# A decoder layer on one core: gate and up products 0 and 1 of tile 0 issued ahead of the mixing products w and k

### What is the reference?

```python
x = x + attn(_layernorm(x), ...)    # time mixing: z = tanh((x + delta*mu_x) @ Wx1); mus = z @ Wx2
                                    # w,k,v,r,g = projections of (x + delta*mus[path])
                                    # S = S*decay + k v ; o = r . S ; group norm, gate, @ Wo
x = x + xattn(_layernorm(x), ctx)   # 16 heads over 64 context rows
x = x + ffn(_layernorm(x), ...)     # below

# ffn: weights ternary, activations quantised per row to 8 bits
gate = act_quant(x) @ weight_quant(w_gate).T          # 512 -> 2048
up   = act_quant(x) @ weight_quant(w_up).T
h    = fwht(silu(gate) * up)                          # Walsh-Hadamard over 2048
out  = act_quant(h) @ weight_quant(w_down).T
```

### What does the change do?

Three engines issue the same instructions in another order. TensorE issues the gate and up products 0 and 1 of tile 0 before the mixing products w and k. ScalarE copies the transposed quantised rows out of PSUM before it computes the tanh of the low rank product. VectorE does gating products 0 and 1 before the blends of w and k. Everything is inside turns that have both `back` and `ahead`; other turns keep their order.

```diff
@@ tensor: turn
                 if quantize_now:
                     weight_total(0)
+                if back:
+                    k_gate_up(k, 0, range(0, 2))
                 if ahead:
                     mus(p, "w", "k")
-                if back:
-                    k_gate_up(k, 0, range(0, 2))
@@ scalar: turn
                 if fold_now:
                     fold(1)
+                if back:
+                    k_quantized(k)
                 if ahead:
                     f_tanh(p)
-                if back:
-                    k_quantized(k)
@@ vector: turn
                 if fold_now:
                     fold(1)
+                if back:
+                    k_gated(k, 0, range(0, 2))
                 if ahead:
                     blend(p, "w")
                     blend(p, "k")
                     add_x(p, "k")
-                if back:
-                    k_gated(k, 0, range(0, 2))
```

### What does the profiler show before the change?

One profiled execution on the slowest core, in us unless ns is written; L12 is line 12 of the kernel. 1 busy time (PEld: TensorE's weight loads), 2 busy tenths in 40 slices (PEclk: granted clock), 3 DMA queues, 4 the chain that ended last, 5 costly groups with the idle time before them and its releaser, 6 DMA issues.

```text
span 1313.7 us, 15287 instructions
## 1 busy us (share of the span) xinstructions
PE 1104.0 (84%) x5014; PEld 647.4 (49%) x5014; DVE 911.9 (69%) x1536; ACT 558.4 (43%) x1246; POOL 317.9 (24%) x216
## 2 busy tenths in 40 slices
PE   6998882736899999898989898999899989777665
PEld 3565441522466446644664466446644674344243
DVE  3357846648778877877788768876887689556364
ACT  2211243512455355435544544455444544444342
POOL 1015110123311531153125211621262135002000
PEclk9798986868999999999999999999999999988787
DMA  9584873515200620162025202520251025110000
GB/s 369 200 238 109 276 241 144 192 32 128 98 17 17 161 97 16 41 159 76 17 49 160 81 0 47 163 81 0 49 160 65 0 49 161 64 48 17 16 0 16
DMA packets 64562, 126.63 MB, mean 96 GB/s; under 512 B 6368, under 2 KB 39392, under 8 KB 60000
## 3 DMA queue, kind: packets, MB, share of 16 engines
q1 hardware_dynamic: 62464, 110.92, 28.5%
q10 hardware_dynamic: 2016, 14.68, 3.3%
HBM read 71.05 MB, written 20.97 MB: 70 GB/s over the span
## 4 chain that ended last, share of the span: by engine, by line
PE 54%; DVE 23%; ACT 10%; issue 8%; DMA 3%; POOL 1%; SPq 1%; DVEq 0%; POOLq 0%; ACTq 0%
PE bank L446 28%; PE bank L683 4%; PE bank L729 4%; DVE work L1437 4%; DVE work L1563 4%; PE bank L544 3%; PE bank L496 2%; PE bank L604 2%; PE bank L488 2%; DVE work L1562 2%; ACT work L945 1%; PE bank L720 1%; PE bank L473 1%; DVE work L1453 1%; DVE work L1318 1%
## 5 line engine op out<-in xcount | busy, mean ns | idle before, releaser
L446 PE MATMUL bank<-work,wp 128*128 128x256 f32 (+2 forms) x960 | 234.0, 400 | 25.4 <-POOL work L1775 19.5
L1784 POOL TENSOR_TENSOR work<-work 128x1024 f32<-128x1024 f32 x62 | 149.9, 2421 | 292.5 <-DMA work<-work 292.5
L446 PE MATMUL bank<-wf,work 128*128 128x512 bf16 (+1 forms) x800 | 208.3, 415 | 12.2 <-issue 4.1
L446 PEld LDWEIGHTS bank<-work,wp 128*128 128x128 f32 (+2 forms) x960 | 178.7, 191 | 74.1 <-POOL work L1775 22.0
L1437 DVE TENSOR_TENSOR_SCAN work<-bank,work 128x256 f32<-128x256 f32 x248 | 165.9, 732 | 21.5 <-POOL work L1784 15.3
L446 PEld LDWEIGHTS bank<-wf,work 128*128 128x128 bf16 (+1 forms) x800 | 82.9, 108 | 130.2 <-issue 39.7
L1775 POOL TENSOR_TENSOR work<-work 128x512 f32<-128x512 f32 x64 | 69.7, 1108 | 316.5 <-DVE work L1392 316.5
L683 PE MATMUL bank<-gv,work 128*128 128x512 f32 x256 | 118.8, 604 | 3.6 <-ACT work L1069 2.1
L446 PE MATMUL bank<-gv,work 128*128 128x512 f32 x256 | 116.9, 600 | 0.9 <-ACT work L1048 0.8
L1057 ACT ACTIVATE work<-bank,st 128x64 f32<-128x64 f32 x256 | 76.1, 328 | 83.7 <-DVE st L1498 83.4
L544 PE MATMUL bank<-zx,wp 32*128 32x256 f32 x320 | 70.4, 430 | 29.3 <-DVE work L1392 14.6
(11 more groups left out here) (146 smaller groups left out, 1558.5 us busy)
## 6 DMA issues: line engine op xcount, KB each, us to landing
work<-work SPq DMA_DIRECT2D x248, 128.0 KB, 2.4
gv<-g_scratch SPq DMA_DIRECT2D x16, 1024.0 KB, 7.7
wf<-in_pairs SPq DMA_DIRECT2D x8, 1792.0 KB, 8.8
gv<-v_scratch ACTq DMA_DIRECT2D x14, 1024.0 KB, 5.1
v_scratch<-wf SPq DMA_DIRECT2D x64, 128.0 KB, 2.6
g_scratch<-gv SPq DMA_DIRECT2D x8, 1024.0 KB, 10.7
work<-in_ffn SPq DMA_DIRECT2D x6, 1088.0 KB, 6.6
work<-in_ffn SPq DMA_DIRECT2D x3, 1920.0 KB, 7.3
```

The costliest lines, as they stand in the source:

```text
L446: last = mm(dst, l, r, start=(n == 0), stop=(n == len(pairs_) - 1), **kw)
L1784: g.tensor_tensor(kv, kv, kT[:, m, :].unsqueeze(1).to_broadcast([P, 4, C]), ALU.mult).then_inc(s["kv_ready"], 1)
```

### How long did it take before?

| quantity | before |
|---|---|
| median of 3 runs | 1308.64 us (1304.02 to 1311.53) |
| the profiled execution, its own time | 1315.5 us |
| its span | 1313.7 us |
| granted TensorE clock over the span | 0.926 |
| PE (TensorE) busy | 1104.0 us, 84% |
| DVE (VectorE) busy | 911.9 us, 69% |
| ACT (ScalarE) busy | 558.4 us, 43% |
| POOL (GpSimd) busy | 317.9 us, 24% |
| chain that ended last | PE 54%, DVE 23%, ACT 10%, issue 8% |
| one `blend` or one gating product on DVE (L1392, L1547) | 683 and 684 ns |
| one silu on ACT (L1091) | 0.69 us |
| one `add_x` on POOL (L1775) | 1108 ns |

### What did the forecast say?

The prediction took TensorE to bound the turn where the change acts. Four turns 1.4 us later and two 0.6 us earlier gave 4 x 1.4 - 2 x 0.6 = 4.4 us, say 4; forecast 1312.5 us, range 1303 to 1319.

### Faster or slower?

The kernel now needs 1.2% more time.

The changed kernel takes 1325.26 us (median of 4 runs, 1320.46 to 1326.30) beside 1310.09 us for the kernel before: a ratio of 1.0116, with a 95% interval of 1.0073 to 1.0159. It is slower, by 15.2 us. The profiled execution took 1325.62 us, with a span of 1323.8 us beside 1313.7.

A forecast was written before the change was run, and what follows sets the result against it.

The forecast's parts named there:

- Gate and up start about 1.1 us after the transposes: TensorE's first wait, 2.08 us for tanh before: transposes end about 622.7, copy takes 1.00 us, gate and up run from 623.8.
- Tanh's table load comes into the open, silu needs another, gating ends late, and the v products wait: ScalarE to VectorE: two loads of 1.28 us, gating ends near 630.5, then w's blend, 0.68 us a half, frees v's banks.
- In a turn at full clock the w projection starts 1.4 us later, in one at half clock 0.6 us earlier: TensorE's w projection: start near 633.6 instead of 632.17; at half clock gate and up take 6.1 us instead of 3.6.
- The count: Of the six changed turns, four were taken as at full clock and two as at half clock.
- Whatever moves the start of the w projection moves the rest of the turn by as much: From the w projection to the Hadamard products the chain of waits stays on TensorE, so the rest shifts with its start.
- a way out: Shorter first wait keeps full clock in two slow turns, 3.2 us each; blends cost half; ends near 1301 us; no separate chance.

### Why was the prediction wrong?

The change is 15.2 us slower (1325.26 us beside 1310.09); forecast were 1312.5 us, in a range that ended at 1319. **The main cause is one group of VectorE's new order: the gating products, which wait for ScalarE's tanh, a table load and silu, stand ahead of the blend of w, which frees the PSUM banks that TensorE's v products need.** With that group alone put back the changed kernel took 1302.45 us, 22.8 us less; with that group alone moved in the kernel before it took 1324.54 us, 14.5 us more. The loss comes in two forms, a later start of the w projection at the same clock, and more time at half clock.

- *Gate and up start about 1.1 us after the transposes.* Nearly: TensorE's wait there was 1.34 us.
- *Tanh's table load comes into the open, silu needs another, gating ends late, and the v products wait.* Right, order by order: the two loads of 1.28 us are on the chain, and TensorE waited 1.68 us where the forecast implied 1.8. By the Trainium skill's page "ScalarE: Activation LUTs", section "What ACT_TABLE_LOAD costs", a load takes about 1283 ns, and the trace agrees with its 1.28 us. That exposed load is not a loss in itself, though: with the blends ahead of gating again and both loads still there, the kernel was faster than the one before by 0.6%.
- *In a turn at full clock the w projection starts 1.4 us later, in one at half clock 0.6 us earlier.* Both sizes were near. In the two turns that had run at full clock it started 1.36 and 1.75 us later, and in the four where the clock had fallen 0.57, 0.48, 1.59 and 0.71 us earlier. The count was wrong: four turns were taken at full clock and two at half, and it was the other way round. With the right count the same sum gives 2 x 1.4 - 4 x 0.6 = 0.4 us, no change, and measured was 0.2 us earlier over all six turns. So that slower was forecast at all comes from the miscount, and is luck.
- *Whatever moves the start of the w projection moves the rest of the turn by as much.* **This step failed.** It put every change behind that start at nothing. From the start of the projection to the decay products TensorE took 8.79 us in each of the six turns before, at full clock. In the changed kernel the same products took 10.27 to 11.62 us, at a mean granted clock of 0.75 to 0.85: 65.4 us in sum beside 52.7, so 12.7 us more, which is the whole growth of the six stretches (12.5 us). Before, the clock fell for some 24 us in all, in four turns, each time ahead of the projection, so the start came out even only because the saving there hid some 6 us of later work. Changed, it fell in all six, for some 38 us, each time during the new wait or behind it, and 26 of the 38 us lie behind the start of the projection.

The prediction had named a way out: the shorter first wait keeps the clock up. Its first half came true. Gate and up ran at full clock in all six turns behind a wait of 1.34 us; with ScalarE's order alone put back that wait was 2.5 to 2.8 us, and the clock fell about where gate and up start in five of six turns. But in the changed kernel the fall only moved to a later place.

Why the clock fell there was narrowed by two fills of the new wait. With TensorE kept busy through it by 32-row products the kernel took 1330.93 us and the clock fell as before; with seven products of 128 rows and 512 columns at nearly the same place it took 1309.44 us and the clock stood at 1.00 in all six stretches. So the fall does not need the wait, and the wide products kept it away. What TensorE did ahead of the fall and around it in the changed kernel was narrow products and a wait: w and k on 32 rows, 1.68 us of nothing, v on 32 rows, and w's projection, 64 columns wide. In the kernel before, gate and up, which are wide, stand between the products of w and k and those of v; the new order takes them away from there. Such a run of narrow products does not always bring the fall: with VectorE's group put back the same products ran without the wait, and the clock stayed at 1.00 in three of the six turns. The Trainium skill's page "TensorE: Matmul & The Clock Gate", Part 1, says that the clock follows how busy the engine has been recently. If busy is read as the profile's busy time, that alone did not decide it here: 2.15 us busy of 2.15 with narrow products, and then 1.90 of 1.90, did not hold the clock, and the measurement goes before the sentence.

What stays open: whether rows, columns, type or place of the products count; why the clock fell in only some turns of the kernel before, which have the same work; and how the 15.2 us divide exactly. In the profiled executions, which differ by 10.1 us, some 6 to 7 us of the 12.5 us in the six stretches are the clock's and the rest is lateness. In the medians the clock's share is probably larger: the mean clock over the whole run was 0.925 in the middle of the four runs of the changed kernel and 0.932 to 0.933 in the middle of 18 later runs of the kernel before, whose profiled execution had only 0.926. That is some 198 and 177 us at half clock, and half of the difference is 11 us, an estimate from these clocks and spans. The wide fill took back 15.8 us in the medians and 16.2 us in the six stretches of the profiled executions.

### What carries over to other kernels?

When an engine's queue is reordered, look at what the moved instruction waits for and at what stands behind it: a read that frees another engine's bank must not stand behind one that waits on a longer chain, even where its own engine is idle. Of a change whose three orders go together, try each alone: here two of the three together made the kernel faster (1302.45 us beside 1310.09) and the third cost more than that. A sum that follows when one piece of work starts must also price what runs behind it: here that start did not move on average (0.2 us in six turns), and the work behind it grew by 12.7 us. And a forecast for TensorE should carry a term for the clock wherever it leaves narrow products and a wait side by side with nothing wide between them.

### What did the runs show of the hardware that was not expected?

Seven extra products of 128 by 512, 1.69 us of work thrown away in each of six turns, made the changed kernel 15.8 us faster (1309.44 us beside 1325.26), with the granted clock at 1.00 in the six stretches. Extra 32-row products at nearly the same place cost 5.7 us, and the clock fell all the same. Turns of the same work can differ by a fall of the clock alone: in the kernel before, stretches with the same instructions took 18.60 us at a mean clock of 1.00 and 21.93 us at 0.84. And the same extra time at half clock can lie ahead of a given piece of work or behind it, depending on the order: none of it lay behind the start of the w projection before, and 26 of 38 us in the changed kernel.
